# Half-width guard sums, earlier weight loads, and score products in twos in the last rounds of the causal attention of a four-layer hybrid block

## What was changed

The guard of layer a first takes the elementwise maximum of the two halves of the squared chunk on VectorE ("sm"), then sums 256 columns instead of 512 and takes the maximum of 256. The first loads of Wk, Wq and of the first half of Wv wait for input tiles to land (0 and 2) instead of for layer-norm statistics (of tiles 0 and 1). `keep` is 0 for all of layer a. The planner then orders everything anew.

```diff
-                keep = 0 if (here["c"] < 6 if here["L"] == "a" else late) else 1
+                keep = 0 if (here["L"] == "a" or late) else 1
                 if mode == "s" or two or full <= keep:
...
-            group(("N", L, x, p, s), len(ks), prio, ks, "DVE", 0.7)
+            job(("sm", L, x, p, s), "DVE", 0.35, prio - 1000, ks)
+            group(("N", L, x, p, s), 1, prio, [("sm", L, x, p, s)], "DVE", 0.42, each=0.11)
...
-        job(("wv", L, j), "POOL", 1.2, -5.5 if j == 0 else 0.3, [("wq", L, 2, 0)] if j else [("ln1", "x", 1)], 2097152)
+        job(("wv", L, j), "POOL", 1.2, -5.5 if j == 0 else 0.3, [("wq", L, 2, 0)] if j else [("xl", "x", 2)], 2097152)
...
-                pre = [("ln1", "x", 0)]
+                pre = [("xl", "x", 0)]
...
-                    return mm(o, ONES[:], SQ[P.sqslot[(L, x, p, sets_of(L)[s][i])]], start=st, stop=sp)
+                    w = 256 if L == "a" else CH
+                    return mm(o[:, 0:w], ONES[:], SQ[P.sqslot[(L, x, p, sets_of(L)[s][0])]][:, 0:w],
+                              start=st, stop=sp)
...
-                        ins = v_.reduce_max(KMX[:, kc:kc + 1], o, AX.X)
+                        ins = v_.reduce_max(KMX[:, kc:kc + 1], o[:, 0:256 if L == "a" else CH], AX.X)
...
+                elif k == "sm":
+                    _, L, x, p, s = st
+                    v.wait_ge(gSQ, n[("sq", L, x, p, s)])
+                    a = SQ[P.sqslot[(L, x, p, s)]]
+                    v_.tensor_tensor(a[:, 0:256], a[:, 0:256], a[:, 256:512], ALU.max).then_inc(vSM, 1)
...
-                        g.wait_ge(vL1, n[("ln1", "x", 0)])
+                        g.wait_ge(dXX[0], nd[("xl", "x", 0)])
```

More of the change, by code:

```diff
@@ L887, in build_program @@
     for e, kind in (("DVE", "ln1"), ("DVE", "ln2"), ("DVE", "pr"), ("DVE", "ba2"), ("DVE", "ba1"),
-                    ("DVE", "bst1"), ("DVE", "bst3"), ("ACT", "bst2"), ("ACT", "ysq"),
+                    ("DVE", "bst1"), ("DVE", "bst3"), ("DVE", "sm"), ("ACT", "bst2"), ("ACT", "ysq"),
                     ("POOL", "rs"), ("POOL", "sq"), ("POOL", "sa"), ("POOL", "mk"), ("POOL", "neg"), ("POOL", "ob"),
@@ L926, in build_program @@
     vG, vLU, vLO, vB1, vB3 = (sem("v_gate"), sem("v_lu"), sem("v_luo"), sem("v_bst1"), sem("v_bst3"))
+    vSM = sem("v_max")
     vA1, vA2, vSF, vNG = sem("v_ba1"), sem("v_ba2"), sem("v_self"), sem("v_ngam")
@@ L1022, in operands @@
                     else:
-                        t.wait_ge(gSQ, n[("sq", L, x, p, s)])
+                        t.wait_ge(vSM, n[("sm", L, x, p, s)])
                 elif k == "C":
@@ L1610, in _ @@
                     if L == "a" and j == 0:
-                        g.wait_ge(vL1, n[("ln1", "x", 1)])
+                        g.wait_ge(dXX[2], nd[("xl", "x", 2)])
                     elif L == "f1":
```

## The computation

```python
x = x + attn_a(layernorm(x))   # causal, 16 heads of 64; q, k, v, o projections 1024 x 1024
x = x + ffn(layernorm(x))      # full attention with gated low-rank experts in q, k, v, o
x = x + attn_b(layernorm(x))   # retention scan, norm, silu gate
x = x + ffn(layernorm(x))      # the same weights again

def attn_a(x):
    q, k, v = split_heads(x @ Wq.T), split_heads(x @ Wk.T), split_heads(x @ Wv.T)
    s = where(causal, q @ k.T * 64**-0.5, -inf)
    return (softmax(s) @ v) @ Wo.T
```

## Baseline

| | |
|---|---|
| profiled execution | 2051.48 us; span of its slowest core 2049.6 us |
| TensorE / ScalarE / VectorE / GpSimd busy | 1968.1 / 1460.2 / 928.7 / 639.7 us |
| chain that ended last | PE 80%, ACT 7%, issue 5%, DVE 4%, POOL 3% |
| exponential, 128x1024 (L1210) | 1143 ns mean, 1312 of them |
| guard sums (L1079) and maxima (L1340) | 128 each, 64 of them in layer a |
| 16 projection products of 512 columns in a row (L1076 at 22.00 us) | 3.61 us in all |
| first score product / last exponential of layer a | 29.8 us / about 486.5 us |
| granted TensorE clock of the eight cores | 0.993 to 0.996 |

### Its profile

How to read it: one execution, slowest core, us unless ns; L and a number is a source line. 1 busy time by engine, 2 the same in 40 slices (tenths; PEclk the granted TensorE clock), 3 DMA queues, 4 the chain that set the end, 5 groups by cost and what they waited for, 6 DMA issues and landing times.

```text
span 2049.6 us, 56363 instructions; the slowest of 8 cores (2045.7 to 2049.6 us)
## 1 busy us (share of the span) xinstructions
PE 1968.1 (96%) x21439; PEld 965.0 (47%) x21439; DVE 928.7 (45%) x1749; ACT 1460.2 (71%) x1475; POOL 639.7 (31%) x820
## 2 busy tenths in 40 slices
PE   7999999999999999999999999998999999999998
PEld 3444454445444444444444444444444444444444
DVE  5556358543532233333464468874532233333222
ACT  2646774595099988999879243431099979999797
POOL 3766454521242013233432022221331022223330
PEclk9999999999999999999999999998999999999999
DMA  5464326343110031110336703233200010111331
GB/s 126 62 124 100 79 52 159 81 105 94 52 33 12 2 68 38 33 33 23 125 133 131 120 1 124 83 119 112 69 13 12 2 33 32 34 39 45 127 123 63
DMA packets 51301, 144.27 MB, mean 70 GB/s; under 512 B 6240, under 2 KB 12384, under 8 KB 50784
## 3 DMA queue, kind: packets, MB, share of 16 engines
q1 hardware_dynamic: 29808, 109.10, 15.6%
q0 software_dynamic: 19504, 31.46, 10.5%
q10 hardware_dynamic: 1728, 0.11, 0.1%
HBM read 138.55 MB, written 33.55 MB: 84 GB/s over the span
## 4 chain that ended last, share of the span: by engine, by line
PE 80%; ACT 7%; issue 5%; DVE 4%; POOL 3%; DMA 0%; ACTq 0%; DVEq 0%; POOLq 0%; SPq 0%
PE psx L1161 19%; PE psd L1133 18%; PE psd L1076 9%; ACT MISC L1210 6%; PE psd L1093 6%; PE psd L1097 6%; PE psd L1069 5%; PE psx L1076 4%; PE psx L1093 2%; PE psx L1069 2%; PE psx L1097 1%; PE psd L1054 1%; PE psd L1079 1%; POOL MISC L1589 1%; DVE MISC L1466 1%
## 5 line engine op out<-in xcount | busy, mean ns | idle before, releaser
L1210 ACT ACTIVATE MISC<-psd,NEGC 128x1024 bf16<-128x1024 f32 x1312 | 1343.1, 1143 | 344.6 <-PE psd L1133 226.5
L1161 PE MATMUL psx<-VT,MISC 128*128 128x65 bf16 x10368 | 536.3, 194 | 23.3 <-ACT MISC L1210 12.9
L1161 PEld LDWEIGHTS psx<-VT,MISC 128*128 128x128 bf16 x10368 | 393.7, 97 | 315.6 <-issue 310.6
L1133 PE MATMUL psd<-XA,KT 64*128 64x256 bf16 x4096 | 386.3, 273 | 17.6 <-ACT MISC L1210 14.0
L1133 PEld LDWEIGHTS psd<-XA,KT 64*128 64x128 bf16 x4096 | 129.4, 94 | 284.0 <-issue 272.9
L1552 POOL TENSOR_TENSOR MISC<-KT 128x512 bf16<-128x512 bf16 x96 | 101.3, 1056 | 480.5 <-DVE KT L1321 259.0
L1076 PE MATMUL psd<-XB,MISC 128*128 128x512 bf16 x768 | 226.7, 379 | 1.5 <-DVE MISC L1349 1.3
L1406 DVE RECIPROCAL RC<-psx 128x4 f32<-128x4 f32 x192 | 34.5, 180 | 275.5 <-PE psx L1161 273.9
L1069 PE MATMUL psd<-W,XB 128*128 128x512 bf16 x384 | 106.7, 379 | 0.0
L1595 POOL TENSOR_TENSOR XB<-XB 128x1024 f32<-128x1024 f32 x32 | 75.0, 2351 | 100.0 <-DMA XB<-Xs 100.0
L1097 PE MATMUL psd<-XA,KT 128*128 128x512 bf16 x456 | 105.3, 379 | 0.0
(11 more groups left out here) (193 smaller groups left out, 2305.7 us busy)
## 6 DMA issues: line engine op xcount, KB each, us to landing
Xs<-XA SPq DMA_DIRECT2D x32, 512.0 KB, 2.7
XB<-Xs SPq DMA_DIRECT2D x32, 512.0 KB, 3.4
XA<-xin SPq DMA_DIRECT2D x16, 512.0 KB, 4.5
MISC<-fWk SPq DMA_DIRECT2D x16, 512.0 KB, 4.4
MISC<-fWq SPq DMA_DIRECT2D x16, 512.0 KB, 3.4
MISC<-fWo SPq DMA_DIRECT2D x16, 512.0 KB, 3.6
Xs<-XB SPq DMA_DIRECT2D x16, 512.0 KB, 3.0
XA<-Xs SPq DMA_DIRECT2D x16, 512.0 KB, 3.9
```

What stands on the lines that cost most here:

```text
L1133: ins = mm(pd[:, h * 512 + kb * 256 + q0:h * 512 + kb * 256 + 256], ks[64 * h:64 * h + 64, :], q[64 * h:64 * h + 64, q0:], start=True, sto ...
L1161: ins = mm(o[:, g0:g0 + 65], w, vhead(2 * c["m"] + kb, 2 * p + h), start=c["first"] and kb == 0 and qb == 0 and h == 0, stop=c["last"] and ...
L1210: s_.activation(RING[i % NRING], PSD[P.slot[i]][:], AF.Exp, bias=NEGC[:, nc_:nc_ + 1], scale=ASCALE if L == "a" else 1.0).then_inc(aX, 1)
```

## On the chip

The kernel now needs 1.1% more time.

The changed kernel is slower: ratio to the kernel before 1.0112, 95% interval 1.0092 to 1.0132; it took 2073.6 to 2077.3 us (median 2074.9) against 2050.9 to 2053.4. In some executions, the profiled one of the changed kernel among them, the cores of one die run at a lower clock and take longer, so all times here are medians of the other executions, and the rows of the changed kernel are those of core 2, on the other die, as are those of the kernel before where the two are compared (2048.3 us there).

The account below looks back on a forecast made before the run. Layer a bound by TensorE up to about 420 us, ScalarE full as well in block 7. 2052.3 - 5.5 - 4 - 0.7 + 4.5 = 2046.6 us; predicted 2046.5 us, range 2037 to 2056 us.

Parts of the forecast that it names:

- guard sums and loads: Layer a: half-width guard sums take work off full TensorE, 5.5 us won; weight loads issued earlier by GpSimd, 0.7 us won.
- pairs of score tiles in query block 6: Block 6, TensorE-bound, 28 pairs: joining two score tiles saves 0.17 us each, 4.8 us, counted as 4 won.
- pairs in block 7: Block 7, ScalarE also full: about 13 pairs lose 0.48 us each, 6 us, less what singles lost anyway; 4.5 us lost.
- The first half: Block 7: pairs leave ScalarE idle 0.48 us each as long as TensorE has other work to put between them.
- The second half: Block 7, other work gone early: a pair's first score can start during the second exponential, so ScalarE is full again.
- The slow side it named: Block 7: all 32 pairs cost 0.48 us, TensorE idle beside, 15.4 us lost, 2057.5 us; slower by over 0.2% given 0.17.
- off the path: VectorE in layer a: trades a shorter maximum for one more short operation, claimed not to add to the time.
- The tail: Behind the last exponential of layer a: claimed to stay as it is.

Follow-up runs that it names:

- the kernel with 512-column sums: The kernel before with the new pair rule alone, guard sums of 512 columns and old load waits kept: 2072.5 us, ratio 1.0086.

## Review

### Why the prediction was wrong

It forecast 2046.5 us, faster; measured were a ratio of 1.0112, 2074.9 us. Its sum had 6.2 us won by guard sums and loads, 4 us won by pairs of score tiles in query block 6, and 4.5 us lost by pairs in block 7. Measured, each as the difference of two medians: about 3 us won, 6.6 lost, 18 lost.

**Main cause.** In the rounds of query block 7, single score tiles had kept ScalarE full, 8.05 us for a unit (one pair of heads, there 8 tiles); in pairs a unit took 10.8 us while TensorE had other work and 11.2 us after that, and block 7 grew from 64.4 to 87.3 us. With the old rule alone put back in the changed kernel block 7 took 64.3 us and the kernel 2050.2 us; the new rule alone in the kernel before gave 87.8 us and 2072.5 us. The planner puts a pair into the list only when both score slots are free. So it stands behind the PV of the tile whose exponential still runs, and behind all that follows that PV; with other work or at half clock TensorE reaches it when the second exponential is ending or has ended, and ScalarE waits.

**The step that failed.** The prediction said that pairs leave ScalarE idle only as long as TensorE has other work; that this work runs out early; and that then the first score of a pair starts while the second exponential runs, so that ScalarE is full again: about 13 pairs at 0.48 us, 4.5 us net. The first half was too small: gaps with other work were 0.40 to 0.98 us, while 0.48 us was the gap of one pair read in an earlier block. The second half held for six exponentials, 6.22 us without a gap. Then TensorE, busy 7.4 of 10 us, was granted half its clock, on core 2 for the remaining 54 us; a score pair took 1.08 us instead of about 0.6, and the gap was 0.43 us again. The fall of the clock was not in the prediction at all, although the profile before shows one, to 0.81 from 500 to 510 us, behind the attention. The Trainium skill, "TensorE: Matmul & The Clock Gate", section "A second HAM failure mode: psum-queue depth-cycling", tells of another kernel in which frequent short idles between groups of products made the clock go back and forth between its two levels. The trace agrees that short idles go with a fall, 0.50 with no wait of TensorE over 1.3 us; back and forth it went on core 0 alone of the undisturbed die, and on core 2 it stayed down until the block ended.

**How much the clock was.** With idle products (results unused) that held the clock at 1.00 the time was no better, 2075.6 us: they stood ahead of the pairs in turn. With at most one in a row a unit took 9.84 us on core 2, where the clock held, against 11.23 at half clock; with two 10.28, without limit 10.70. So one product less is worth 0.43 us, and with none at full clock about 9.4 us would be left: an estimate from those three. Core 0 of the changed kernel has one unit in which the clock came back without any idle product; there ScalarE waited 2.09 us at the start of the unit, still at half clock, and after that no pair was late:

```profile
493.20 8.48 ACT L1214 ACTIVATE MISC<-psd,NEGC 128x1024 bf16<-128x1024 f32 x8 [2.09 <-PE psd L1137]
```

```profile
496.00:498.00 2.00, 1.17 (x23) 0.66 (x19) 0.00 (x0) 2.00 (x3) 0.00 (x0) 1.00 0.00 0
```

So at full clock the prediction's second half holds inside a unit, and what the order still costs is the start of each unit. Of the 3.2 us that a late unit lost, 1.4 to 1.8 is then the clock and the same again the order. Over the five late units the clock is some 7 to 9 us of the 23; the order is the rest.

**The slow side it named.** All 32 pairs of block 7 at 0.48 us, 2057.5 us: the right mechanism as to the order, without the clock, and mis-sized. Block 7 lost 22.9 us, 0.7 us per pair, because of gaps up to 0.98 us with other work, 1.0 us at each unit's start even with one idle product in a row (PV waits there for VectorE, and the pair stands behind it), and the half clock.

**Block 6.** The prediction took pairs to save 4 us of switches there, where it had read ScalarE as busy 8.26 of 15 us. With pairs in block 6 alone the kernel took 2056.8 us, 6.6 us more than with single tiles in both blocks. The mean load hid that ScalarE works there in bursts at its full pace, with waits for the next bound between them; in the kernel before (core 2):

```profile
377.95 21.26 ACT L1210 ACTIVATE MISC<-psd,NEGC 128x1024 bf16<-128x1024 f32 x21 [9.89 <-POOL NEGC L1582]
```

In the first unit nine exponentials in a row in 9.15 us became pairs with gaps of 0.7 to 0.8 us: 10.45 instead of 7.04 us, 3.4 us lost. The remaining 88.0 us of the block did not get shorter, and block 7, though its tiles were single, took 2.0 us more on core 2. Where the switches saved in block 6 went stays open. In the kernel with 512-column sums the pairs of block 6 did not cost (from the end of block 5 to the end of block 6 it took 98.7 against 101.0 us), so a few microseconds depend on how the whole list falls out.

**What was right.** Guard sums and earlier loads were taken as 6.2 us; without the pairs the kernel gained, by a ratio of 0.9973 (0.9948 to 0.9997), but by the medians only 3.0 us, half of that. A sum takes 0.108 us less, as said. It is not all gain: with the old rule put back TensorE waits 6.7 us up to 330 us (11 times) for the new maximum on VectorE, a wait that the prediction put "off the path"; that kernel is 2.9 us behind the kernel before at the end of block 5 (core 2) and wins in block 6, 95.1 against 101.0 us. So it is not shown that the 3.0 us come from the shorter sums and not from the order that the planner made anew. The earlier loads brought nothing that can be seen: Wk is issued at 8.1 instead of 10.5 us, but the first scores start at 30.7 instead of 30.8 us, since the first projection still waits for the transposed input (ScalarE's copy). The tail from the last mask to the first score of the next layer stayed, 79.0 us before and 78.7 us in the changed kernel.

### What to carry to other kernels

Where two engines are both full, look at the order in which the limiting one's input stands in the other's list: work that saves the feeder a switch but puts the feed behind something that waits for the limiting engine costs more than the switch, here 0.7 us a pair in block 7, where a switch was worth 0.17 us. Mean load by window is not enough to say that an engine has room; read the unit-to-unit distances and look for bursts. And when a change takes work out from between the waits of TensorE, ask what clock it will be granted then.

### What the runs showed of the hardware

VectorE's new maximum of two halves in SBUF takes 0.28 us alone, but 64 of them average 0.50 us and the longest takes 2.15 us. Timeline of the changed kernel, GpSimd and VectorE:

```profile
145.81 1.16 POOL L1598 TENSOR_TENSOR MISC<-MISC,TRIs 128x512 bf16<-128x512 bf16 x1
145.96 2.15 DVE L1407 TENSOR_TENSOR MISC<-MISC 128x256 bf16<-128x256 bf16 x1 [0.33 <-POOL MISC L1561]
146.92 1.04 POOL L1561 TENSOR_TENSOR MISC<-XB 128x512 bf16<-128x512 bf16 x1
...
149.60 0.28 DVE L1407 TENSOR_TENSOR MISC<-MISC 128x256 bf16<-128x256 bf16 x1
...
155.24 1.04 POOL L1561 TENSOR_TENSOR MISC<-KT 128x512 bf16<-128x512 bf16 x1
155.38 1.04 DVE L1407 TENSOR_TENSOR MISC<-MISC 128x256 bf16<-128x256 bf16 x1 [0.59 <-POOL MISC L1561]
```

Started just after a two-input product on GpSimd, the maximum ends 0.14 us after that product has ended (156.42 against 156.28 us); at 145.96 it sat through two of them. At 149.60 us, with GpSimd free, it took 0.28 us. The Trainium skill, "SBUF — State Buffer", section "SBUF: two separate sides", says that the two engines share a pair of SBUF ports that one instruction holds to its end, a VectorE operation with two SBUF inputs among them; the trace agrees, 1.04 and 2.15 us against 0.28.

TensorE's granted clock fell in a stretch (450 to 460 us on core 2 of the changed kernel) in which it was busy 7.39 of 10 us, in waits of at most 1.0 us each, and stayed at 0.50 there for 54 us until the block was over; on core 0 it was back at 1.00 from 496 to 500 us and then fell again. Idle products kept it at 1.00 through block 7 on all eight cores without a limit, on seven with at most two in a row, and on core 2 alone with at most one.
